# FFN1 bias by TensorE, hidden parts straight from PSUM, another order of prologue and end

### What does this kernel compute?

```python
qkv = x @ Wqkv + bqkv                        # x: 16 x 512 x 256
scores = q @ k.T / 16, masked to |kpos - qpos| <= 128
x = layernorm(x + softmax(scores) @ v @ Wout + bout)

def quantize(W):                             # to -1, 0, 1
    return clip(round(W / (mean(abs(W)) + 1e-5)), -1, 1)

h = relu(x @ quantize(W1).T + b1)            # 256 -> 1024
x = layernorm(x + h @ quantize(W2).T + b2)   # 1024 -> 256
```

### What was edited?

FFN1: b1 lies as rows in B1R (a 128x512 tile: hi in rows 0 and 64, lo in rows 32 and 96, the rest zero). A matmul against a tile of ones starts each bank of an FFN1 step with it. ScalarE makes the hi part with one relu from PSUM, VectorE the lo part as max(psum, 0) - hi; the tile H32 and GpSimd's share are gone, and f1 and f2 have LAG 0. Prologue: the weights but wqkv are transferred after the second stack, their sums and thresholds are taken when the first sequence's attention starts, quantising is in eight pieces, three on VectorE and five on GpSimd, wqkv is split in two parts, a stack's hi parts are sent before its lo parts exist, and 14 pairs of dummy matmuls go first on TensorE. End: after the last sequence, 14 pairs of dummy matmuls stand before x1t and 8 before the first FFN1 step.

```diff
-LAG = {..., "x1t": 0, "f1": 2, "op": 0, "f2": 1}
+LAG = {..., "x1t": 0, "f1": 0, "op": 0, "f2": 0}
+WARM_END = {"x1t": 14, ("f1", 0): 8}
+WARM_UP = 14
...
-        B1C = sb("b1_cols", [P, FC])
+        B1R = sb("b1_rows", [P, FC * P // 2], F32R)
+        ONES_R = sb("ones", [P, S], F32R)
...
+        DVE_CHUNKS, POOL_CHUNKS = (0, 1, 4), (2, 3, 5, 6, 7)
... sync
-                        if at == -2:
-                            more_weights()
...
                         stack(b + 1, v, at == -1)
+                        if at == -1 and v == 1:
+                            more_weights()
... tensor
+            pe.wait_ge(s_ident, 1)
+            for _ in range(WARM_UP):
+                for i, rows in enumerate((LOWER, UPPER)):
+                    pe.matmul(PG[:, i, 0:P], IDN[rows, :], IDN[rows, :], start=True, stop=True)
...
+            def warm(out, times, width=S):
+                for _ in range(times):
+                    for i, rows in enumerate((LOWER, UPPER)):
+                        pe.matmul(out[i][:, 0:width], WQKV[0][rows, 0, 0:P], WQKV[0][rows, 1, 0:width], start=True, stop=True)
... in_halves
+                if bias is not None:
+                    for k, rows in enumerate((LOWER, UPPER)):
+                        pe.matmul(out[k][:, :], bias(rows), ONES_R[rows, :], start=True, stop=False, skip_group_check=True)
... side_work
+                if at == B and fresh:
+                    warm(out, WARM_END.get(step, 0))
...
-                    reader[k] = [(s_hr, FC, 2 * p + 2, dr)]
+                              lambda rows: B1R[rows, P * p:P * p + P])
... reader of f1 is now s_hl, FC, 2 * p + 2, dr
... scalar, step
                     if at == -1 and v == 0:
-                        weight_sums(0)
+                        v_weights()
+                    if at == 0 and v == 0:
+                        weight_sums()
... scalar, f1
-                        n = FC * r + f
-                        if n > 1:
-                            act.wait_ge(*rest_done(n - 2))
-                        act.activation(H32[:, i, :], PG[:, 2 * k + i, :], ACT.Relu, bias=B1C[:, f:f + 1]) \
-                            .then_inc(s_hr, 1)
-                        act.wait_ge(s_hr, n + 1)
-                        act.activation(HID[0][:, f, :], H32[:, i, :], ACT.Identity).then_inc(s_hh, 1)
+                        act.activation(HID[0][:, f, :], PG[:, 2 * k + i, :], ACT.Relu).then_inc(s_hh, 1)
... vector, f1
-                        if f not in REST_ON_POOL:
-                            dve.wait_ge(s_hh, FC * r + f + 1)
-                            dve.tensor_tensor(HID[1][:, f, :], H32[:, i, :], HID[0][:, f, :].bitcast(F32),
-                                              ALU.subtract).then_inc(s_hld, 1)
+                        dve.wait_ge(s_hh, FC * r + f + 1)
+                        dve.scalar_tensor_tensor(HID[1][:, f, :], PG[:, 2 * k + i, :], 0.0,
+                                                 HID[0][:, f, :].bitcast(F32), ALU.max, ALU.subtract).then_inc(s_hl, 1)
... vector, step
+                    if at == 0 and v == 0:
                         other_weights()
                         thresholds()
+                        dve.wait_ge(s_thr, 1)
+                        for n in range(len(DVE_CHUNKS)):
+                            quantise(n)
```

More of the change, by code:

```diff
@@ L38 @@
 MASKED = -1e30
-CONSTANTS = 8
+CONSTANTS = 9
 PCOL = {1: (0, 384, 0, 384), 2: (768, 384, 128, 384), 3: (1536, 512, 256, 256), 0: (1792, 512, 0, 256)}
@@ L245, in postln_layer @@
         RC = sb("recip", [P, 2, 2 * TB])
-        H32 = sb("hidden", [P, 2, S])
         OT = [sb("oT_x1T_hi", [P, KC, S], F32R), sb("oT_x1T_lo", [P, KC, S], F32R)]
@@ L279, in postln_layer, with chunk @@
         FLAT = "p c n -> p (c n)"
[L280 to L289, removed]
+        PRF = [PR[:, k].rearrange("p g w -> p (g w)") for k in range(2)]
+        WQRAW = PRF[0][:, 0:KC * 3 * D].rearrange("p (c n) -> p c n", c=KC)
+        W2RAW = PRF[1][:, 0:FC * D]
+        WORAW = PRF[1][:, FC * D:FC * D + KC * D]
+        W1RAW = [X1[:, :, :].rearrange(FLAT), PRF[1][:, FC * D + KC * D:FC * D + KC * D + FF]]
+        B1RAW = O[:, 0:2, :].rearrange(FLAT)
+        def chunk(n):
+            if n < 4:
+                return W2RAW[:, S * n:S * n + S], W2Q[:, 2 * n:2 * n + 2, :].rearrange(FLAT), 1
+            k, at = int(n < 6), S * (n % 2)
+            return W1RAW[k][:, at:at + S], W1Q[:, k, at:at + S], 0
+        DVE_CHUNKS, POOL_CHUNKS = (0, 1, 4), (2, 3, 5, 6, 7)
         s_wq = sem("wqkv_in")
@@ L296, in postln_layer @@
         s_const = sem("constants")
+        s_ident = sem("identity_done")
         s_blank = sem("blank_constants")
@@ L300, in postln_layer @@
         s_b2 = sem("bout_b2_in")
+        s_b1 = sem("b1_in")
+        s_b1h = sem("b1_hi_done")
+        s_b1l = sem("b1_lo_done")
         s_abs = sem("abs_sums_done")
@@ L305, in postln_layer @@
         s_wsplit_l = sem("weights_lo")
-        s_quant = sem("weights_quantised")
+        s_quant_d = sem("weights_quantised_by_dve")
+        s_quant_p = sem("weights_quantised_by_pool")
+        s_below_d = sem("weights_below_by_dve")
+        s_below = sem("weights_below_by_pool")
+        s_above = sem("weights_above_by_pool")
         s_x = sem("x_in")
@@ L352, in postln_layer @@
         s_f1f = sem("ffn1_full")
[L353 removed]
         s_hh = sem("hidden_hi_done")
[L355 to L356 removed]
+        s_hl = sem("hidden_lo_done")
         s_f2f = sem("ffn2_full")
@@ L370, in x1_done @@
             return s_x1a, (TB - len(X1_ON_DVE)) * r + t + 1 - by_dve
[L372 to L378, removed]
         block = ctx.enter_context(nc.Block())
@@ L386, in _ @@
             sp.dma_start(WQRAW, wqkv.rearrange("(c p) n -> p c n", p=P)).then_inc(s_wq, 16)
-            sp.dma_start(BQK[:, :], bqk).then_inc(s_small, 16)
-            sp.dma_start(BV[:, :], bv).then_inc(s_small, 16)
             def more_weights():
-                for k in range(2):
+                sp.dma_start(WORAW.rearrange("p (c n) -> p c n", c=KC), wout.rearrange("(c p) n -> p c n", p=P)) \
+                    .then_inc(s_wo, 16)
+                sp.dma_start(W2RAW.rearrange("p (c n) -> p c n", n=D), w2T.rearrange("(c p) n -> p c n", p=P)) \
+                    .then_inc(s_w2, 16)
+                for k in range(KC):
                     sp.dma_start(W1RAW[k], w1T[P * k:P * k + P]).then_inc(s_w1, 16)
[L393 to L396, removed]
+                for row in (0, 32, 64, 96):
+                    blocks = b1.rearrange("(c i n) -> i c n", i=2, n=P)[row // 64:row // 64 + 1]
+                    sp.dma_start(B1RAW[row:row + 1].rearrange("a (c n) -> a c n", n=P), blocks).then_inc(s_b1, 16)
                 sp.dma_start(BOUT[:, :], bout[None, :].to_broadcast([P, D])).then_inc(s_b2, 16)
@@ L409, in stack @@
                 heads = slice(4 * ih, 4 * ih + 4)
[L410 to L413, removed]
+                for part, done in ((0, s_qkh), (1, s_qkl)):
+                    sp.wait_ge(done, 4 * r + 2 * c + 2)
+                    for dst, j, terms in ((SQ, 2 * c, (0, 1, 0)), (SK, 2 * c + 1, (0, 0, 1))):
+                        for t in range(3):
+                            if terms[t] == part:
+                                rows = slice(64 * c + 16 * t, 64 * c + 16 * t + 16)
+                                sp.dma_start(dst[rows, heads, :].bitcast(F32), QK[j][part][half, :].bitcast(F32)) \
+                                    .then_inc(s_stk[v], 16)
             def step(b, at):
@@ L420, in step @@
                         if at == -2:
-                            more_weights()
+                            sp.dma_start(BQK[:, :], bqk).then_inc(s_small, 16)
+                            sp.dma_start(BV[:, :], bv).then_inc(s_small, 16)
                             sp.wait_ge(s_const, CONSTANTS)
@@ L494, in scores @@
                         pe.wait_ge(s_stk[(v + 2) % 4], 96 * (b + v // 2) + 96)
+                if at == 0 and v == 0 and i == 1:
+                    pe.wait_ge(s_thr, 1)
                 if not (at == 0 and v == 0 and i < N_SCORE):
@@ L520, in _, with in_halves @@
             halves = [0]
-            def in_halves(out, terms, filled, passed, ready=None):
+            def in_halves(out, terms, filled, passed, ready=None, bias=None):
                 count = len(terms[0])
+                if bias is not None:
+                    for k, rows in enumerate((LOWER, UPPER)):
+                        pe.matmul(out[k][:, :], bias(rows), ONES_R[rows, :], start=True, stop=False, skip_group_check=True)
                 for swap in range(2):
@@ L537, in in_halves @@
                             cols, lhs, rhs = terms[k][n]
-                            mm = pe.matmul(out[k][:, cols], lhs(rows), rhs(rows), start=(swap == 0 and n == 0),
+                            mm = pe.matmul(out[k][:, cols], lhs(rows), rhs(rows), start=(swap == 0 and n == 0 and bias is None),
                                            stop=(swap == 1 and n == count - 1), skip_group_check=True)
```

(139 more changed lines are left out.)

12 lines of the change are left out of this document (4 added, 8 removed).

### Where does the old version spend its time?

One profiled execution on the slowest core, in us unless ns is written; L12 is line 12 of the kernel. 1 busy time (PEld: TensorE's weight loads), 2 busy tenths in 40 slices (PEclk: granted clock), 3 DMA queues, 4 the chain that ended last, 5 costly groups with the idle time before them and its releaser, 6 DMA issues.

```text
span 1176.7 us, 28808 instructions
## 1 busy us (share of the span) xinstructions
PE 973.5 (83%) x10628; PEld 772.5 (66%) x10628; DVE 813.6 (69%) x2900; ACT 704.1 (60%) x1401; POOL 612.6 (52%) x951
## 2 busy tenths in 40 slices
PE   4798887988798888979798898879888797977866
PEld 2474776766676676767577676767677676666644
DVE  3785868678685867768686767768686867866222
ACT  3254765849485665848476584848567584835613
POOL 1124464655656555655655466565645465554522
PEclk8587899989999898999899899989989998997967
DMA  8654334344452543454263434445254434431000
GB/s 194 71 87 74 48 64 81 60 80 74 75 91 38 93 64 73 66 92 74 58 92 55 81 61 79 75 79 86 39 95 63 81 57 74 74 61 33 11 9 18
DMA packets 58026, 81.82 MB, mean 70 GB/s; under 512 B 8736, under 2 KB 28704, under 8 KB 57888
## 3 DMA queue, kind: packets, MB, share of 16 engines
q1 hardware_dynamic: 57888, 79.99, 40.9%
HBM read 20.19 MB, written 8.39 MB: 24 GB/s over the span
## 4 chain that ended last, share of the span: by engine, by line
PE 47%; ACT 22%; DVE 14%; issue 9%; POOL 4%; DMA 2%; SPq 1%; DVEq 0%; ACTq 0%; POOLq 0%
PE shared L538 24%; PE st L500 8%; PE shared L586 7%; DVE mx L899 7%; ACT probs L749 6%; ACT hidden L825 5%; PE mx L516 5%; ACT hid_hi L828 4%; ACT x L807 2%; PE shared L558 2%; ACT oT_x1T_hi L813 1%; DVE rmax L899 1%; ACT qk_hi L773 1%; POOL probs L1059 1%; PE shared L599 1%
## 5 line engine op out<-in xcount | busy, mean ns | idle before, releaser
L899 DVE CUSTOM_DVE_ANT_0 mx<-mx,band 128x384 f32<-128x384 f32 (+1 forms) x1024 | 479.0, 517 | 250.4 <-PE mx L516 245.5
L749 ACT ACTIVATE probs<-st 128x384 f32<-128x384 f32 (+1 forms) x768 | 365.3, 524 | 186.8 <-PE st L500 183.6
L516 PE MATMUL mx<-k_stack,q_stack 48*128 48x384 f32 (+1 forms) x1024 | 290.7, 371 | 22.3 <-DVE rmax L899 17.2
L1059 POOL TENSOR_SCALAR_AFFINE_SELECT probs<-probs 128x512 f32<-128x512 f32 (+1 forms) x256 | 127.8, 524 | 311.0 <-ACT probs L749 311.0
L500 PE MATMUL st<-q_stack,k_stack 50*128 50x384 f32 (+1 forms) x1024 | 266.7, 355 | 12.3 <-ACT probs L749 7.0
L500 PEld LDWEIGHTS st<-q_stack,k_stack 50*128 50x128 f32 x1024 | 183.8, 209 | 63.7 <-issue 30.7
L516 PEld LDWEIGHTS mx<-k_stack,q_stack 48*128 48x128 f32 x1024 | 186.0, 210 | 50.0 <-DVE rmax L899 39.5
L586 PE MATMUL shared<-probs,v_aug 128*32 128x384 f32 (+1 forms) x2048 | 165.1, 448 | 9.4 <-POOL probs L1063 7.2
L538 PE MATMUL shared<-w2q,hid_hi 64*128 64x256 f32 x1024 | 158.3, 306 | 2.0 <-POOL hid_lo L1104 1.7
L538 PE MATMUL shared<-w2q,hid_lo 64*128 64x256 f32 x1024 | 150.2, 295 | 0.0
L899 DVE DVE_READ_ACCUMULATOR2_ANT rmax<- 128x1 f32 x1024 | 144.2, 141 | 0.0
(11 more groups left out here) (99 smaller groups left out, 1883.5 us busy)
## 6 DMA issues: line engine op xcount, KB each, us to landing
q_stack<-qk_hi SPq DMA_DIRECT2D x128, 128.0 KB, 4.2
k_stack<-qk_hi SPq DMA_DIRECT2D x128, 128.0 KB, 5.0
x_raw<-in_xT SPq DMA_DIRECT2D x16, 512.0 KB, 5.8
q_stack<-qk_lo SPq DMA_DIRECT2D x64, 128.0 KB, 3.9
k_stack<-qk_lo SPq DMA_DIRECT2D x64, 128.0 KB, 5.5
y<-in_x SPq DMA_DIRECT2D x16, 512.0 KB, 6.3
out<-x SPq DMA_DIRECT2D x32, 256.0 KB, 2.2
probs<-in_w2T SPq DMA_DIRECT2D x1, 1024.0 KB, 10.2
```

The source lines that it names most:

```text
L516: mm = pe.matmul(PMX[i % N_MAX][:, col:col + n], SQ[rows, hd, W * m:W * m + W], SK[rows, hd, k0:k0 + n], start=True, stop=True)
L749: act.activation(PR[:, v % 2, g // 2, lo:lo + n], PST[i % N_SCORE][:, 0:n], ACT.Exp, scale=SCALE) \
L899: mx = dve.tensor_tensor_reduce(ps, ps, band, 1.0, -3e38, ALU.add, ALU.max, RMAX[:, g, m:m + 1])
L1059: pool.affine_select(out=pr_before, in_=pr_before, compare_op=ALU.is_ge, fill=0.0, base=0, pattern=[[0, n], [1, W]], channel_multiplier=-1)
```

### How long did it take before?

| what | value |
|---|---|
| time, median of 3 runs | 1170.96 us (1170.34 to 1171.37) |
| profiled execution | 1178.41 us, its span 1176.7 us |
| PE busy | 973.5 us, 83% |
| DVE busy | 813.6 us, 69% |
| ACT busy | 704.1 us, 60% |
| POOL busy | 612.6 us, 52% |
| chain that ended last, by engine | PE 47%, ACT 22%, DVE 14%, issue 9%, POOL 4%, DMA 2% |
| chain, by line | L538 (side matmuls) 24%, L825 (relu) 5%, L828 (hid_hi) 4% |
| one sequence in the chain, L825 at 543.75 us to L825 at 611.53 us | 67.8 us |

### What did the forecast say?

TensorE was taken to bound the steady part, but not alone, within a chain of waits. Steady part about even, start 7 us and end 5 us gained: 1171 - 12 = 1159 us, 8 times in 10 between 1138 and 1182; faster 0.72.

### What happened to the run time?

Run time went down by 2.7%.

The kernel after takes 1141.33 us (median of 4 runs, 1141.01 to 1142.05) against 1171.16 us before: a ratio of 0.9731, interval 0.97 to 0.9762, 29.8 us faster. The forecast was 1159 us.

A forecast was written before the change was run, and what follows sets the result against it.

The forecast's parts named there:

- the other side: Whole kernel slower: TensorE pays 27 us in full, VectorE's waits for relus delay the maxima; 1182 us, slower given 0.21.
- the steady part comes out about even: Sequences between the ends: half of 47 us won against 27 us on TensorE and VectorE's delay; within 15 us.
- The two ends should gain 12 us: Prologue 7 us from later weight work and warm TensorE; end 5 us from dummy matmuls in the LayerNorm wait.
- Half of the 47 us: ScalarE's second hidden-tile pass, some 47 us of the chain; half counted as won, since bank pairs return about as late.
- 27 us of bias matmuls, nearly in full: FFN1 on TensorE: 128 added matmuls at 0.21 us each, 1.7 us per batch row, costing nearly their full time.
- The lo parts on VectorE: FFN1: VectorE makes all eight from PSUM at 745 ns each, 6.0 us per batch row, gaining near 2.7 us of work.

### Why was the prediction right in direction and wrong in size?

The main cause of the gain is not what the change is named after but one number in it: VectorE adds FFN2's first half to x, and so gives its PSUM bank pair back, before it takes the next row maximum and no longer after it. With that swap alone, 14 times in the run and with every other instruction as before, the kernel went from 1173.8 to 1144.5 us (ratio 0.975, interval 0.9709 to 0.9791); the whole change gives 0.9731 (0.97 to 0.9762). The swap is enough for the gain, but not the only way to part of it: with the old order put back in the kernel after, the rest of the change still gives 19 us.

- The direction was right: faster was forecast, with 12 us of gain to 1159 us. The measured gain is 29.8 us, to 1141.3 us. It came from the steady part, where none was forecast, and not from the two ends. That the direction came out right, and the time inside the range, near its low end, was luck. For the other side 1182 us was given; its terms (27 us on TensorE, the ends' gain used up) are not added up to it.
- The step that failed first: "the steady part comes out about even". It summed work added and removed and gave the changed order of VectorE's work no term. The trace of before had it: in 14 of the 16 sequences the transposes of u waited for that addition, 1.1 us of TensorE and 1.3 us of its weight loads at the longest. With the swap the stretch between the two probs x v steps around it takes 11.07 us, at full clock. In the kernel before it took 12.7 us in six sequences, at a granted clock of 1.00, and 14.1 or 14.2 us in the eight others, at 0.88; in one of these, 26 matmuls took 2.88 us at 0.51 and not 1.61 us. That is 1.6 us in each of 14 sequences, 23 us, and some 11 us more in the eight longer ones: 34.5 us, against 32.7 us between the two spans (1176.7 and 1144.0 us). Everything else in a sequence kept its length, 53.5 us before and 53.7 us with the swap.
- "The two ends should gain 12 us" failed too: the new prologue and end alone took 1174.98 us against 1172.74 us. In the prologue the first k stack lands 3.1 us earlier (24.60 against 27.69 us), but VectorE then does the lo parts of Wout and of b1, the thresholds and three pieces of quantising ahead of the first sequence's next maxima, and by the first probs x v step the lead is 0.2 us. The chain of the kernel after, start us, us, what:

```profile
45.88 0.60 DVE wout_lo L894
...
46.51 0.68 DVE b_rows L898
...
47.23 0.69 DVE b_rows L898
...
49.07 1.06 DVE w2q L919
...
50.79 1.05 DVE w2q L919
...
54.06 0.55 DVE mx L932
```

  At the end, the stretch from the last probs x v step on is 1.8 us shorter, with 16 of the dummy matmuls in the chain for 3.37 us (L493 at 1106.84 us).
- "Half of the 47 us" that ScalarE's second pass had in the chain was not needed for any of the gain: with the swap alone, both passes over the hidden tile stay and the kernel took 1144.5 us. What the pass costs by itself is not settled. With it put back, and without bias matmuls, the kernel took 1143.0 us; without it and without bias matmuls, 1112.3 us once and 1135.45 to 1137.87 us three times. While the chain went through those passes TensorE had hardly any time to spare, as this stretch of the kernel before shows (columns: stretch, length, PE, PEld, DVE, ACT, POOL busy, granted clock, DMA share, GB/s):

```profile
541.20:556.00 14.80, 14.43 (x151) 11.94 (x151) 12.26 (x43) 14.21 (x27) 9.61 (x12) 1.00 0.59 92
```

  TensorE is busy for 14.43 of 14.80 us there. The chain names one path; by this row TensorE's own work there is a second one of almost the same length. That this is why the passes could stay is argued, not tried.
- "27 us of bias matmuls, nearly in full" had the size of the work wrong: they hold TensorE for 33 us (0.26 us each). Leaving them out took 29 us off in one run of four and 3 to 6 us in the three others, so whether they cost nearly in full is not settled. The lo parts on VectorE were forecast at 745 ns each and took 681 ns.
- The gain of the swap and the gain of the rest of the change do not add up. With the old order the rest of the change brings 1173.8 to 1154.7 us; with the new order it brings no more than the intervals of 0.975 and 0.9731 allow to be seen. Put on top of the rest, the swap takes 28.7 us out of its 14 stretches, but the rest of each sequence, with the same instructions, becomes 0.95 us longer (53.8 against 52.8 us), 13 us in 14 sequences, and the span falls by 13.2 us (1152.5 to 1139.3). The granted clock falls with it, from 0.95 to 0.92 between 160 and 1040 us and from 0.918 to 0.893 over the span. At half of full speed each missing tenth is a fifth of the span, so 2 x 0.082 x 1152.5 = 189 us at half clock against 2 x 0.107 x 1139.3 = 244 us, an estimate from these means. That the clock is what makes the rest of the sequences longer fits these rows and was not tried.

The Trainium skill's page "TensorE: Matmul & The Clock Gate", section "HAM oscillation — how this bites in real kernels", prices a stretch at half clock at half of its length. By that rule the 55 us more would cost 27 us, an estimate, twice the 13 us by which the rest of the sequences grew; what part of those 55 us TensorE was waiting in, no row here separates.

Still open: which of relu from PSUM, bias in PSUM and the number of row maxima that VectorE takes before its FFN1 work (2 before, 0 after) make up the 19 us that the rest brings with the old order, what decides between 1112 and 1136 us when the bias matmuls are left out, what a second pass of ScalarE costs by itself, and whether the new ends would give something once the order is the new one.

### What carries over to other kernels?

Before pricing added and removed work, read what the change does to the order on each in-order engine, and look in the waits for a bank that is given back one instruction too late: here the swap of a 0.68 us addition with a row maximum, 14 times in the run, was worth 29 us by itself. A rewrite that took 80 us of work from ScalarE was worth 19 us without the swap and, placed on top of it, nothing that could be seen. An engine's share of the chain need not be what the kernel pays for it: ScalarE kept 23% of the chain in the kernel that gained 29 us. Look first how busy TensorE is in the same stretch, and try each number of a schedule alone, in the old kernel and in the new one.

### What was not expected of the hardware?

Sequences of the same instructions took from 65.7 to 67.8 us in one run of the kernel before: 65.9 us in one whose stretch after FFN2's first half ran at a granted clock of 1.00, 67.8 us in the next, where it was 0.88. And a kernel without 128 of its matmuls ran at 1112.3 us once and at 1135.45 to 1137.87 us three times, with a granted clock over the span of 0.926 and of 0.893 to 0.899. So on this kernel the time of the same program can differ by 25 us with the granted clock, and removing waits can come with a lower one: 0.918 to 0.893 when the swap was put on top of the rest of the change. Which of the two, the clock or the time, leads the other was not tried.
